# A selective-scan layer with a routed FFN: the first sequence in two chunks, and a new order on every engine

## The chip, the cores and the metric

The kernel runs on one core of a Trainium2 chip. The metric is the device time of one execution in microseconds (us). The engines are TensorE (PE; its weight loads are PEld), VectorE (DVE), ScalarE (ACT), GpSimd (POOL) and SyncE (SP), which here only issues DMAs. Each runs its own list of instructions in order and waits on semaphores.

## What is computed

Four sequences of 512 tokens with 128 features go through a state-space layer and then a mixture-of-experts FFN, each on a layer-normed input, with its output layer-normed and added to the residual.

```
# x: (4, 512, 128); D_INNER 256, D_STATE 16, D_CONV 4, DT_RANK 64; 8 experts, top 2, D_FF 256
xs, z = split(layernorm(x) @ W_in)
xc = silu(causal_conv4(xs) + conv_b)                    # per channel, 4 taps
dbl = xc @ W_x                                          # 64 for dt, 16 for B, 16 for C
dt = softplus(dbl[:, :64] @ W_dt + b_dt)
h[t] = exp(dt * A) * h[t-1] + (dt * xc) * B             # per channel and state
y = (sum over states of h * C + xc * D) * silu(z)
x = x + layernorm(y @ W_out)
n = layernorm(x)
comb = softmax over the top 2 of softmax(n @ router + bias)
x = x + layernorm(shared(n) + sum over experts of comb * swiglu(n))   # swiglu: silu(n@G)*(n@U)@Dn
```

## The kernel before

The channels lie on partitions in two halves of 128 and the tokens along the free axis. The recurrence is one `tensor_tensor_scan` on DVE for each state. The 8 x 16 = 128 steps are cut into eight passes (`PASSES`: sequence, halves, first and last tile of 128 tokens). Sequences 0 to 2 have one pass for each half with all 512 tokens; sequence 3 has two passes, each with both halves and 256 tokens, with `carry` handing the state over.

Step m does: ACT `decay` makes exp(dt*A) in a PSUM bank of `da` (L730, a ring of three); POOL `inject` makes `dbx` = u*B for two steps at once (L1080, L1086); DVE `scan` (L905) works in place on `da`, and `weigh` (L926, L929) makes `hc` = h*C; PE `add_states` adds `hc` transposed into `y_ps` (L572), after it has put xc*D there (L568) in the first step of a pass. B and C of a sequence go through a DRAM scratch and come back broadcast to all partitions (`load_bc`, L497), in five pieces.

Ahead of a sequence stands its preparation: `stats_a` and `norm_a` (layer norm, DVE and POOL), a transpose (PE `xn`), a split into a high and a low part (ACT, DVE), the convolution folded into W_in as 24 matmuls on the split parts (`c0a` to `c1b`), the gates (`gate0`, `gate1`), Silu (`conv0`, `conv1`), `dbl`, `dt0` and `dt1`, then Abs and Relu (`abs0`, `abs1`), Exp and Ln (`log`) for softplus, and on POOL `step_sizes` for dt and u = dt*xc. For the first half of sequence 0 DVE does this last part itself (`first_u`).

Behind a sequence, by `BLOCKS`, stand the out projection, two layer norms, the router (`lg`, `sort`, `exp`, `sum`, `gap`, `tanh`, `comb`) and the FFN: 9 FFNs (shared and 8 experts) with units `g` (gate), `u` (up), `down`. A block of 512 tokens has 18 units of `g` and of `u`, each three matmuls of 512 columns (L580), and 9 `down` (L624) of 8 matmuls; a block of 256 tokens has 9 units of `g` and `u`, each six matmuls of 256 columns, and 9 `down` of 4. A matmul in plain f32 shows as two instructions. DVE multiplies a unit's gate by its up part (L939), ACT does the Silu of the gates (L744) and the scaled moves of the down results (L762), and POOL adds them (L1097).

The order of the work is written out by hand as tables of ticks, one for each engine (`PE_TABLE`, `ACT_TABLE`, `DVE_TABLE`, `POOL_TABLE`, `SP_TABLE`). A step is 32 ticks; tick 32*m is step m on its engine, `weigh` is at 32*m + 16, negative ticks come before step 0, and -1000 is never. An entry's place in its tuple is the sequence, block or unit that it works on. The ticks only order instructions on one engine; times come from the waits. All DMAs are issued by SP in one order. PSUM has three banks for `da`, one for `y_ps` and four shared ones, handed out by `BANK_OF_TURN`. The first instructions of SP (L504 to L510) load `x` of sequence 0, `w_in`, `conv_t`, the columns, `w_x` and `w_dt`; the other sequences are loaded behind the first broadcasts (L524, L528).

## Time and profile before

| | us |
|---|---|
| runs (3): lowest, median, highest | 438.74, 439.41, 439.51 |
| the profiled execution, as timed | 441.58 |
| its span, first to last instruction | 439.20 |
| PE, DVE, ACT, POOL busy | 346.4, 331.2, 314.0, 283.2 |

A busy PE is not PE at its peak, since the ends of matmuls are modelled; matmuls that overlap in time count once. The column PEclk is the clock granted to TensorE as a share of 2.4 GHz. In timelines, one row can stand for several equal instructions in a row (x4), and the bracket gives the idle time of the engine before it and what ended it. In the table of stages, the busy columns are PE, PEld, DVE, ACT and POOL, in this order.

### The profile page before, as it was taken

The numbers are of one execution on the slowest core, as the hardware profiler recorded it, in microseconds if no ns is written. First come the engines' busy times: TensorE is split into PE (matmuls) and PEld (weight loads), VectorE is DVE, ScalarE is ACT, GpSimd is POOL, SyncE is SP. The second block draws the span as 40 slices with busy tenths as digits, with TensorE's granted clock in tenths as the row PEclk, the third lists the DMA queues.
The fourth block names the chain that finished last, engine by engine and source line by source line (L and its number), as shares of the span: only waits on it lengthen the run. The fifth ranks groups of instructions, "written<-read, shape, count | busy, mean of one in ns | idle before, by whom it ended". The sixth has DMA issues, their size and how long they took to land.

```text
span 439.2 us, 6347 instructions
## 1 busy us (share of the span) xinstructions
PE 346.4 (79%) x2060; PEld 287.5 (65%) x2060; DVE 331.2 (75%) x610; ACT 314.0 (71%) x550; POOL 283.2 (64%) x293
## 2 busy tenths in 40 slices
PE   1754066869566693989999995899999899989992
PEld 0632054638343562778888874788878788889992
DVE  3138099886999975799999795898899999874421
ACT  2269253668333389479999699899979899975752
POOL 5006189698966657836778766766875678637433
PEclk9995569767665576599999999899999999999998
DMA  3049910227720018045000028440000000000000
GB/s 112 0 166 419 417 70 0 109 82 307 286 97 1 0 64 324 2 191 193 0 1 1 2 101 312 192 193 0 1 2 25 1 0 1 2 26 1 1 12 12
DMA packets 8799, 40.95 MB, mean 93 GB/s; under 512 B 1408, under 2 KB 1984, under 8 KB 5312
## 3 DMA queue, kind: packets, MB, share of 16 engines
q1 hardware_dynamic: 8768, 40.57, 24.3%
q8 instruction: 16, 0.26, 0.2%
q14 instruction: 15, 0.12, 0.1%
HBM read 39.25 MB, written 1.31 MB: 92 GB/s over the span
## 4 chain that ended last, share of the span: by engine, by line
PE 43%; ACT 21%; DVE 13%; issue 8%; DMA 7%; POOL 5%; SPq 2%; POOLq 0%; DVEq 0%; ACTq 0%
PE shared L580 20%; PE shared L624 10%; DVE da L905 8%; PE y_ps L572 6%; DMA x<-x_in 5%; ACT da L730 4%; ACT L730 3%; POOL dbx L1080 3%; ACT L744 3%; ACT ring L744 2%; ACT ffn_one L762 2%; PE shared L652 2%; PE y_ps L568 2%; DMA ring<-conv_t 1%; SPq L497 1%
## 5 line engine op out<-in xcount | busy, mean ns | idle before, releaser
L1080 POOL TENSOR_TENSOR dbx<-u,bc 128x1024 f32<-128x1024 f32 x47 | 111.2, 2369 | 66.7 <-DVE da L905 40.8
L905 DVE TENSOR_TENSOR_SCAN da<-da,dbx 128x512 f32<-128x512 f32 (+1 forms) x128 | 137.5, 1086 | 13.2 <-ACT da L730 13.1
L572 PE MATMUL y_ps<-ident,hc 128*128 128x128 f32 x512 | 93.1, 320 | 55.0 <-DVE hc L926 53.0
L730 ACT ACTIVATE da<-dt,a_neg 128x512 f32<-128x512 f32 (+1 forms) x160 | 91.5, 602 | 53.3 <-DVE hc L926 52.9
L572 PEld LDWEIGHTS y_ps<-ident,hc 128*128 128x128 f32 x512 | 70.0, 163 | 79.1 <-DVE hc L926 66.1
L624 PE MATMUL shared<-down_sb,ring 128*128 128x128 f32 x576 | 74.0, 280 | 1.3 <-ACT gz L852 0.6
L580 PE MATMUL shared<-x2t_hi,ffn_hi 128*128 128x512 f32 (+1 forms) x180 | 71.1, 395 | 4.2 <-ACT ring L744 2.2
L624 PEld LDWEIGHTS shared<-down_sb,ring 128*128 128x128 f32 x576 | 70.4, 195 | 4.6 <-issue 1.8
L926 DVE TENSOR_TENSOR hc<-da,bc 128x512 f32<-128x512 f32 x96 | 66.1, 688 | 9.1 <-PE y_ps L572 6.5
L939 DVE TENSOR_TENSOR ring<-ring,shared 128x512 f32<-128x512 f32 x72 | 49.0, 681 | 26.4 <-PE shared L580 21.6
L580 PE MATMUL shared<-x2t_hi,ffn_lo 128*128 128x512 f32 (+1 forms) x180 | 63.4, 352 | 0.0
L580 PE MATMUL shared<-x2t_lo,ffn_hi 128*128 128x512 f32 (+1 forms) x180 | 63.3, 352 | 0.0
L1097 POOL TENSOR_TENSOR ffn_sum<-ffn_sum,ffn_one 128x512 f32<-128x512 f32 (+1 forms) x40 | 42.5, 1062 | 24.1 <-ACT ffn_one L762 24.0
L744 ACT ACTIVATE ring<-shared 128x512 f32<-128x512 f32 x72 | 41.0, 596 | 15.2 <-PE shared L580 14.3
L1086 POOL TENSOR_TENSOR dbx<-u,bc 128x1024 f32<-128x1024 f32 x16 | 38.1, 2381 | 18.9 <-DVE da L905 18.9
L762 ACT ACTIVATE ffn_one<-shared,comb 128x128 f32<-128x128 f32 x128 | 37.3, 369 | 13.3 <-PE shared L624 13.3
L580 PEld LDWEIGHTS shared<-x2t_hi,ffn_hi 128*128 128x128 f32 x180 | 34.6, 192 | 11.0 <-ACT ring L744 4.2
L730 ACT ACT_TABLE_LOAD x29 | 37.2, 1283 | 1.4 <-DVE dt L1025 0.9
L580 PEld LDWEIGHTS shared<-x2t_hi,ffn_lo 128*128 128x128 f32 x180 | 34.4, 191 | 4.8
L580 PEld LDWEIGHTS shared<-x2t_lo,ffn_hi 128*128 128x128 f32 x180 | 34.6, 192 | 2.4 <-issue 0.2
L744 ACT ACT_TABLE_LOAD x23 | 29.5, 1283 | 3.2 <-PE shared L580 2.8
L905 DVE TENSOR_TENSOR_SCAN da<-da,carry,dbx 128x256 f32<-128x256 f32 x32 | 22.2, 739 | 0.4 <-ACT da L730 0.4
(130 smaller groups left out, 466.2 us busy)
## 6 DMA issues: line engine op xcount, KB each, us to landing
bc<-bc_scratch SPq DMA_DIRECT2D x24, 1024.0 KB, 7.0
bc<-bc_scratch SPq DMA_DIRECT2D x16, 512.0 KB, 6.6
ring<-gate_t SPq DMA_DIRECT2D x1, 1152.0 KB, 17.4
down_sb<-down_t SPq DMA_DIRECT2D x1, 1152.0 KB, 23.1
ring<-up_t SPq DMA_DIRECT2D x1, 1152.0 KB, 5.1
x<-x_in SPq DMA_DIRECT2D x4, 256.0 KB, 20.4
out<-ffn_sum SPq DMA_DIRECT2D x3, 256.0 KB, 2.0
ring<-conv_t SPq DMA_DIRECT2D x1, 512.0 KB, 5.9
```

Of the source, the lines that this page charges most:

```text
L572: final = nc.tensor.matmul(y_ps[:, i * P:(i + 1) * P], hc[:, m % 2, i * P:(i + 1) * P], ident[:], is_transpose=True, start=False, stop=(n ...
L580: final = nc.tensor.matmul(dst, w, v, start=(start and i == 0 and j == 0), stop=(stop and i == len(pairs) - 1 and j == 2))
L624: final = nc.tensor.matmul(ps[:, i * P:(i + 1) * P], ring[:, v % UNIT_RING, at:at + P], down_sb[:, e, k, :], start=(k == 0), stop=(k == 1))
L730: final = nc.scalar.activation(da[m % DA_RING][:, i * size:(i + 1) * size], dt[:, rot(s, c), pass_tokens(p)], ACT.Exp, scale=a_neg[:, c, n ...
L744: nc.scalar.activation(ring[:, v % UNIT_RING, 0:n], at("g", b, q)[:, 0:n], ACT.Silu).then_inc(free_of("g", b, q), 1)
L762: final = nc.scalar.activation(ffn_one[:, j % 2, t, :], ps[:, i * P:(i + 1) * P], ACT.Copy, scale=comb[:, b % 2, t, e - 1:e])
L905: final = nc.vector.tensor_tensor_scan(da[m % DA_RING][:, cols_i], da[m % DA_RING][:, cols_i], dbx[:, m // 2 % 2, m % 2, cols_i], carry[:, ...
L926: nc.vector.tensor_tensor(hc[:, m % 2, :], da[m % DA_RING][:], bc[:, 1, n, :], ALU.mult).then_inc(hc_ready, 1)
L939: nc.vector.tensor_tensor(unit, unit, at("u", b, q)[:, 0:unit_cols(b)], ALU.mult).then_inc(free_of("u", b, q), 1)
L1080: nc.gpsimd.tensor_tensor(dbx[:, m // 2 % 2], u[:, r:r + 1, :].to_broadcast([P, 2, TOKENS]), bc[:, 0, n:n + 2, :], ALU.mult).then_inc(dbx_ ...
L1086: nc.gpsimd.tensor_tensor(dbx[:, m // 2 % 2, :, 0:2 * size].rearrange("p n (c t) -> p n c t", c=HALVES), u[:, rot(s, 0):rot(s, 0) + HALVES ...
L1097: nc.gpsimd.tensor_tensor(ffn_sum[:, b % 2, tl], ffn_sum[:, b % 2, tl], ffn_one[:, (N_EXPERTS * b + e - 1) % 2, tl], ALU.add).then_inc(ffn ...
```

## The change

The first sequence gets two passes with both halves and 256 tokens each, as the last one has. It also becomes two blocks of 256 tokens behind the scan, and two chunks (`CHUNKS`) ahead of it: norm, convolution, gates, `dbl`, step sizes and `bc` loads are done for each chunk, with narrow tiles, both halves in one PSUM bank. The gate and up units of its FFN are the narrow ones.

All of `x` is loaded at the start: the first two tiles first, then `conv_t` ahead of `w_in`, the rest behind `w_dt`. `down_sb` is loaded behind the second chunk's `bc`. The first chunk is normalised by DVE, with POOL only doing the power. The taps are multiplied and split in two pieces. PE does 9 f32 matmuls of the identity with itself once `ident` is there, and 9 more behind the first transposes; they write `y_ps`, which is started anew later. Two Exp of one column make ACT load that table early. Every table of ticks is new, in the same form; in the diff only the rows of the preparation and a few others are shown. In the new order the ticks from 4065 on hold 15 `g`, 17 `u` and 18 `down` on PE, where the old one has 12, 17 and 18. By passes of 512 ticks PE has, from the second pass to the eighth, `g` 7, 6, 3, 5, 10, 15, 11 and `u` 3, 7, 6, 4, 8, 14, 13 and `down` 2, 7, 6, 3, 4, 7, 7 (before, from the fourth to the eighth: `g` 8, 10, 11, 16, 15, `u` 7, 11, 10, 16, 11 and `down` 2, 7, 4, 8, 6). DVE's gate multiplications are 2, 7, 5, 5, 7, 15, 13 (before 5, 11, 9, 17, 12), and 18 in the tail in both.

```diff
-PASSES = ((0, (0,), 0, TILES), (0, (1,), 0, TILES), (1, (0,), 0, TILES), (1, (1,), 0, TILES),
+PASSES = ((0, (0, 1), 0, 2), (0, (0, 1), 2, TILES), (1, (0,), 0, TILES), (1, (1,), 0, TILES),
           (2, (0,), 0, TILES), (2, (1,), 0, TILES), (3, (0, 1), 0, 2), (3, (0, 1), 2, TILES))
 STEPS = len(PASSES) * D_STATE
-BLOCKS = ((0, 0, TILES), (1, 0, TILES), (2, 0, TILES), (3, 0, 2), (3, 2, TILES))
-LAST_PASS = (1, 3, 5, 6, 7)
+BLOCKS = ((0, 0, 2), (0, 2, TILES), (1, 0, TILES), (2, 0, TILES), (3, 0, 2), (3, 2, TILES))
+LAST_PASS = (0, 1, 3, 5, 6, 7)
+CHUNKS = ((0, 0, 2), (0, 2, TILES), (1, 0, TILES), (2, 0, TILES), (3, 0, TILES))
+WARM = 9
...
 PE_TABLE = {
-    "dt1": (-3, 673, 1698, 2692),
-    "gate0": (-2, 321, 801, 2691),
-    "gate1": (-1, 577, 1665, 2721),
-    "xn": (-200, 161, 641, 802),
-    "c0a": (-190, 225, 737, 2529),
-    "c0b": (-180, 226, 738, 2530),
-    "c1a": (-170, 257, 739, 2532),
-    "c1b": (-160, 289, 769, 2535),
-    "y": (513, 1569, 1697, 2275, 2593, 3045, 3590, 4067),
-    "dbl": (-150, 578, 1601, 2628),
-    "dt0": (-140, 674, 1634, 2632),
-    "out": (1633, 2337, 3105, 3650, 4070),
-    "x2": (1793, 2534, 3297, 3813, 4082),
+    "xn": (-200, -8, -3, 962, 1793),
+    "c0a": (-190, -7, 385, 1441, 2369),
+    "c1a": (-180, -6, 417, 1505, 2531),
+    "gate0": (-5, -4, 481, 1633, 2657),
+    "dbl": (-170, -2, 578, 1634, 2659),
+    "dt0": (-160, -1, 641, 1697, 2691),
+    "c0b": (-1000, -1000, 386, 1442, 2401),
+    "c1b": (-1000, -1000, 449, 1537, 2593),
+    "y": (482, 1121, 1569, 2113, 2625, 3045, 3585, 4068),
+    "out": (545, 1154, 2146, 3141, 3713, 4071),
+    "gate1": (-1000, -1000, 577, 1665, 2977),
+    "dt1": (-1000, -1000, 642, 1729, 2753),
+    "x2": (705, 1283, 2370, 3300, 3846, 4082),
...
 ACT_TABLE = {
-    "gate0": (65, 612, 1761, 2913),
-    "split": (257, 258, 289, 321, 611, 641, 642, 737),
-    "xn": (-200, 290, 769, 1890),
-    "conv0": (-190, 609, 1633, 2691),
-    "dbl": (-180, 738, 1697, 2698),
-    "log": (-160, 834, 1796, 2818),
+    "xn": (-200, -1, 68, 1281, 2401),
+    "gate0": (65, 67, 643, 1761, 2817),
+    "conv0": (-190, 66, 641, 1665, 2721),
+    "dbl": (-180, 69, 674, 1763, 2820),
+    "log": (-160, 161, 833, 1889, 2913),
+    "split": (257, 289, 290, 321, 513, 514, 545, 546),
...
 DVE_TABLE = {
-    "stats_a": (-210, 145, 625, 754),
-    "xn": (-200, 241, 753, 2322),
-    "x2": (1841, 2625, 3378, 3889, 4091),
+    "stats_a": (-210, -3, -1, 849, 1682),
+    "xn": (-200, -2, 401, 1361, 2385),
+    "x2": (769, 1345, 2449, 3377, 3953, 4091),
     "first_u": (-100,),
...
 POOL_TABLE = {
-    "dt1": (193, 1089, 1921, 2882),
-    "norm_a": (-200, 194, 705, 834),
-    "split": (257, 321, 449, 513, 642, 706, 707, 833),
-    "dt0": (-1000, 961, 1859, 2881),
+    "norm_a": (-1000, 62, 63, 962, 1729),
+    "dt0": (-1000, 193, 898, 1921, 3010),
+    "split": (257, 321, 385, 386, 513, 577, 578, 641),
+    "dt1": (-1000, -1000, 899, 1985, 3012),
...
-            sp.dma_start(x[:, 0], x_in[0]).then_inc(ld_x[0], 16)
-            sp.dma_start(w_in_raw, w_in).then_inc(ld_w_in, 16)
+            sp.dma_start(x[:, 0, 0:2], x_in[0][:, 0:2]).then_inc(ld_first_x, 16)
             sp.dma_start(conv_raw, conv_t.rearrange("(a k) c -> a k c", a=1)
                          .to_broadcast([P, D_CONV, D_INNER])).then_inc(ld_conv, 16)
+            sp.dma_start(w_in_raw, w_in).then_inc(ld_w_in, 16)
             sp.dma_start(col_sb[:], cols).then_inc(ld_cols, 16)
             sp.dma_start(w_x_sb[:], w_x).then_inc(ld_w_x, 16)
             sp.dma_start(w_dt_sb[:], w_dt).then_inc(ld_w_dt, 16)
+            sp.dma_start(x[:, 0, 2:], x_in[0][:, 2:]).then_inc(ld_x[0], 16)
+            for i in range(1, SEQS):
+                sp.dma_start(x[:, i], x_in[i]).then_inc(ld_x[i], 16)
             for g in SP_TICKS.span:
-                if (s := SP_TICKS.at("dbl", g)) is not None:
-
-                    wait_free(sp, "dbl", s)
-                    sp.dma_start(bc_scratch[s].rearrange("k n t -> (k n) t"), dbl[DT_RANK:, :]).then_inc(bc_stored, 16)
-                    sp.wait_ge(bc_stored, 16 * (s + 1))
-                    if s == 0:
-                        for j in range(4):
+                if (k := SP_TICKS.at("dbl", g)) is not None:
+
+                    wait_free(sp, "dbl", k)
+                    sp.dma_start(bc_scratch[CHUNKS[k][0], :, :, chunk_cols(k)].rearrange("a n t -> (a n) t"),
+                                 dbl[DT_RANK:, chunk_cols(k)]).then_inc(bc_stored, 16)
+                    sp.wait_ge(bc_stored, 16 * (k + 1))
+                    if k == 0:
+                        for j in range(len(PIECES)):
                             load_bc(0, j)
 
-                        sp.wait_ge(w_in_ready, 2)
+                        sp.wait_ge(w_in_ready, 3)
                         load_ffn(0)
-                        load_bc(0, 4)
-                        sp.dma_start(x[:, 1], x_in[1]).then_inc(ld_x[1], 16)
                         sp.dma_start(w_out_sb[:], w_out).then_inc(ld_w_out, 16)
-                        sp.dma_start(down_sb[:], down_t).then_inc(ld_down, 16)
-                        for i in range(2, SEQS):
-                            sp.dma_start(x[:, i], x_in[i]).then_inc(ld_x[i], 16)
                         sp.dma_start(router_sb[:], router_t).then_inc(ld_router, 16)
                         sp.dma_start(bias_sb[:], bias_r.rearrange("(a e) -> a e", a=1)
                                      .to_broadcast([P, N_EXPERTS])).then_inc(ld_bias, 16)
+                    if k == 1:
+                        for j in range(len(PIECES)):
+                            load_bc(1, j)
+                        sp.dma_start(down_sb[:], down_t).then_inc(ld_down, 16)
...
+            def convolve(k, c, taps):
+                wait_free(pe, "xn", k)
+                first = taps[0] == 0
+                i = 0 if narrow(k) else c
+                ps = take("conv", k, i) if first and c == halves_in(k)[i][0] else at("conv", k, i)
+                n = len(chunk_tiles(k)) * P
+                t0 = CHUNKS[k][1] * P
+                ch = slice(c * P, (c + 1) * P)
+                for tap in taps:
+                    if k == 0 and tap % 2 == 0:
+                        pe.wait_ge(w_in_ready, 1 + tap // 2)
+                    final = three(ps[:, (c - halves_in(k)[i][0]) * n:][:, 0:n],
+                                  [((tap_hi[:, tap, ch], tap_lo[:, tap, ch]),
+                                    (xnt_hi[:, t0 + tap:t0 + tap + n], xnt_lo[:, t0 + tap:t0 + tap + n]))],
+                                  start=(tap == 0), stop=(tap == D_CONV - 1))
+                if taps[-1] == D_CONV - 1 and c == halves_in(k)[i][-1]:
+                    final.then_inc(full_of("conv", k, i), 1)
...
+            def warm_up():
+                for _ in range(WARM):
+                    nc.tensor.matmul(y_ps[:, 0:P], ident[:], ident[:], start=True, stop=True)
+            pe.wait_ge(ident_ready, 1)
+            warm_up()
             for g in PE_TICKS.span:
                 if (m := step_at(g)) is not None:
                     add_states(m)
                 if (p := PE_TICKS.at("y", g)) is not None:
                     pe.wait_ge(gated, p + 1)
                     turn_tiles(take("y", p), y_parts(p)).then_inc(full_of("y", p), 1)
-                if (s := PE_TICKS.at("xn", g)) is not None:
-                    pe.wait_ge(xn_ready, s + 1)
-                    if s == 0:
-                        pe.wait_ge(ident_ready, 1)
-                    turn_tiles(take("xn", s), [xn[:, t, :] for t in range(TILES)]).then_inc(full_of("xn", s), 1)
+                if (k := PE_TICKS.at("xn", g)) is not None:
+                    if k == 0:
+                        pe.wait_ge(first_xn, 1)
+                    else:
+                        pe.wait_ge(xn_ready, k)
+                    turn_tiles(take("xn", k), [xn[:, t, :] for t in chunk_tiles(k)]).then_inc(full_of("xn", k), 1)
+                    if k == 0:
+                        warm_up()
...
             high(gate_w_hi[:], w_in_raw[:, D_INNER:]).then_inc(w_in_hi, 1)
-            act.wait_ge(taps_raw, 1)
-            high(tap_hi[:], tap_raw).then_inc(w_in_hi, 1)
+            for i in range(2):
+                act.wait_ge(taps_raw, i + 1)
+                high(tap_hi[:, 2 * i:2 * i + 2], tap_raw[:, 2 * i:2 * i + 2]).then_inc(w_in_hi, 1)
...
+                        if k == 0:
+                            act.wait_ge(consts_ready, 1)
+                            nc.scalar.activation(r_half[:, 0:1], half_neg[:, 0:1], ACT.Exp)
...
+            def first_norm():
+                tl = slice(0, 2)
+                dve.wait_ge(stats_ready["a"], 1)
+                link(nc.vector.tensor_scalar(minus_mean["a"][:, tl], mv["a"][:, tl, 0], -1.0, None, ALU.mult))
+                dve.wait_ge(first_rs, 1)
+                for t in range(2):
+                    final = nc.vector.tensor_scalar(xn[:, t, :], x[:, 0, t, :], minus_mean["a"][:, t:t + 1],
+                                                    rs["a"][:, t:t + 1], ALU.add, ALU.mult)
+                final.then_inc(first_xn, 1)
+            def split_w_in():
+                dve.wait_ge(ld_w_in, 16)
+                dve.wait_ge(ld_conv, 16)
+                for i in range(2):
+                    taps = slice(2 * i, 2 * i + 2)
+                    nc.vector.tensor_tensor(tap_raw[:, taps], conv_raw[:, taps], w_in_raw[:, 0:D_INNER]
+                                            .rearrange("p (a c) -> p a c", a=1)
+                                            .to_broadcast([P, 2, D_INNER]), ALU.mult).then_inc(taps_raw, 1)
+                for i in range(2):
+                    taps = slice(2 * i, 2 * i + 2)
+                    dve.wait_ge(w_in_hi, 2 + i)
+                    low(tap_lo[:, taps], tap_raw[:, taps], tap_hi[:, taps]).then_inc(w_in_ready, 1)
+            def first_steps():
+                cols_k, n = chunk_cols(0), 2 * P
+                dve.wait_ge(sp_step, 2)
+                for c in range(HALVES):
+                    final = nc.vector.tensor_scalar(dt[:, c, cols_k], at("dt", 0, 0)[:, c * n:(c + 1) * n],
+                                                    b_dt[:, c:c + 1], 0.0, ALU.add, ALU.max)
+                final.then_inc(free_of("dt", 0, 0), 1)
+                wait_free(dve, "dt", 0, 0)
+                dve.wait_ge(sp_ready, 1)
+                both = slice(0, HALVES)
+                nc.vector.tensor_tensor(dt[:, both, cols_k], dt[:, both, cols_k], u[:, both, cols_k],
+                                        ALU.add).then_inc(dt_dve, 1)
+                dve.wait_ge(dt_dve, 1)
+                nc.vector.tensor_tensor(u[:, both, cols_k], dt[:, both, cols_k], xc[:, :, cols_k],
+                                        ALU.mult).then_inc(u_dve, 1)
+                dve.wait_ge(u_dve, 1)
+                dve.wait_ge(bc_loaded[0][0], 16)
+                for i in range(2):
+                    nc.vector.tensor_tensor(half_view(dbx[:, 0, i, :]), u[:, both, cols_k],
+                                            bc[:, 0, i:i + 1, cols_k].to_broadcast([P, HALVES, n]),
+                                            ALU.mult).then_inc(first_dbx, 1)
...
+            pool.wait_ge(stats_ready["a"], 1)
+            link(nc.gpsimd.tensor_scalar(ve["a"][:, 0:2], mv["a"][:, 0:2, 1], EPS, None, ALU.add))
+            nc.gpsimd.tensor_tensor(rs["a"][:, 0:2], ve["a"][:, 0:2], half_neg[:, 0:2], ALU.pow).then_inc(first_rs, 1)
+            pool.wait_ge(ld_cols, 16)
+            for c in range(HALVES):
+                nc.gpsimd.tensor_scalar(d_diag[:, c, :], ident[:], d_par[:, c:c + 1], None, ALU.mult).then_inc(diag_ready, 1)
...
-                if (s := POOL_TICKS.at("norm_a", g)) is not None:
-                    rstd("a", s, slice(0, TILES))
-                    if s >= 1:
-                        wait_full(pool, "xn", s - 1)
-                    normalise("a", xn, s, range(TILES)).then_inc(xn_ready, 1)
-                    if s == 0:
-                        pool.wait_ge(ident_ready, 1)
-                        pool.wait_ge(ld_cols, 16)
-                        for c in range(HALVES):
-                            nc.gpsimd.tensor_scalar(d_diag[:, c, :], ident[:], d_par[:, c:c + 1], None,
-                                                    ALU.mult).then_inc(diag_ready, 1)
+                if (k := POOL_TICKS.at("norm_a", g)) is not None:
+                    rstd("a", k, slice(*CHUNKS[k][1:]))
+                    if k >= 2:
+                        wait_full(pool, "xn", k - 1)
+                    normalise("a", xn, CHUNKS[k][0], chunk_tiles(k)).then_inc(xn_ready, 1)
```

## Rows read from the trace of the kernel before

**Rows 1.** Page, parts 1 and 2: busy time by engine, DMA rate in 40 slices
```profile
PE 346.4 (79%) x2060; PEld 287.5 (65%) x2060; DVE 331.2 (75%) x610; ACT 314.0 (71%) x550; POOL 283.2 (64%) x293
...
GB/s 112 0 166 419 417 70 0 109 82 307 286 97 1 0 64 324 2 191 193 0 1 1 2 101 312 192 193 0 1 2 25 1 0 1 2 26 1 1 12 12
```

**Rows 2.** Busy by stage: window, us, busy per engine (instructions), PEclk, DMA share, GB/s
```profile
0.00:34.36 34.36, 16.10 (x56) 10.84 (x56) 9.70 (x21) 14.49 (x19) 6.50 (x25) 0.97 0.33 104
34.36:77.99 43.63, 21.15 (x98) 15.74 (x98) 31.25 (x42) 22.18 (x31) 31.44 (x22) 0.66 0.54 218
77.99:117.94 39.95, 30.18 (x128) 22.30 (x128) 32.84 (x50) 26.17 (x37) 33.78 (x31) 0.71 0.51 189
117.94:149.06 31.12, 18.47 (x72) 12.80 (x72) 30.46 (x34) 11.06 (x16) 21.88 (x11) 0.55 0.16 65
149.06:200.83 51.77, 41.12 (x202) 32.42 (x202) 39.65 (x74) 39.62 (x59) 32.35 (x33) 0.75 0.34 128
200.83:240.57 39.74, 39.72 (x266) 34.37 (x265) 38.94 (x62) 38.87 (x68) 29.48 (x20) 1.00 0.12 48
240.57:289.87 49.30, 42.91 (x253) 34.84 (x252) 39.41 (x73) 43.15 (x71) 35.50 (x36) 0.97 0.39 145
289.87:345.20 55.33, 53.06 (x353) 46.29 (x352) 49.20 (x126) 51.22 (x104) 38.58 (x41) 1.00 0.09 35
345.20:390.27 45.07, 42.53 (x300) 37.86 (x300) 42.52 (x89) 41.72 (x88) 30.86 (x36) 1.00 0.01 2
390.27:439.20 48.93, 41.14 (x343) 40.01 (x341) 17.21 (x47) 25.54 (x63) 22.81 (x45) 0.96 0.03 11
```

**Rows 3.** Timeline, DVE in p0: start, us, operation, idle before and releaser
```profile
54.39 0.87 DVE L885 BATCH_NORM_STATS2 bn_a<-x 128x6 f32<-128x128 f32 x4 [10.70 <-DMA x<-x_in]
```

**Rows 4.** The chain that ended last: start, us, what (x is instructions)
```profile
12.38 8.59 PE shared L580 x24
...
32.71 21.66 DMA x<-x_in
...
79.33 2.07 PE y_ps L568 x8
```

**Rows 5.** Timeline of the start up to the first scan
```profile
7.61 1.44 DVE L1004 TENSOR_TENSOR ring<-ring 128x1024 f32<-128x1024 f32 x1 [2.91 <-DMA ring<-conv_t]
...
21.01 0.69 ACT L847 ACTIVATE xc<-shared,col_sb 128x512 f32<-128x512 f32 x1 [2.42 <-PE shared L580]
...
31.04 0.69 DVE L1027 TENSOR_TENSOR u<-dt,xc 128x512 f32<-128x512 f32 x1
...
33.10 1.23 DVE L905 TENSOR_TENSOR_SCAN da<-da,dbx 128x512 f32<-128x512 f32 x1
```

**Rows 6.** The chain again: FFN pieces at the full rate
```profile
196.96 1.79 PE shared L624 x16
...
200.99 1.39 PE shared L580 x6
...
395.12 1.43 PE shared L580 x12
```

**Rows 7.** Timeline, POOL: the power and the normalising of two tiles
```profile
401.21 0.71 POOL L1105 TENSOR_TENSOR rs_c<-ve_c,half_neg 128x2 f32<-128x2 f32 x1
402.03 0.89 POOL L1113 TENSOR_SCALAR x<-x,minus_mean_c,rs_c 128x128 f32<-128x128 f32 x2
```

**Rows 8.** Timeline, DVE in p7: the pair of half scans of a step
```profile
384.20 1.39 DVE L905 TENSOR_TENSOR_SCAN da<-da,carry,dbx 128x256 f32<-128x256 f32 x2
```

**Rows 9.** Timeline, ACT: an exponential of 512, a table load, pairs of 256
```profile
76.85 0.69 ACT L730 ACTIVATE da<-dt,a_neg 128x512 f32<-128x512 f32 x1 [1.17 <-DVE hc L926]
...
349.63 1.28 ACT L730 ACT_TABLE_LOAD   x1
350.92 1.67 ACT L730 ACTIVATE da<-dt,a_neg 128x256 f32<-128x256 f32 x4
...
369.23 0.87 ACT L730 ACTIVATE da<-dt,a_neg 128x256 f32<-128x256 f32 x2
```

381 lines of the change are left out of this document (200 added, 181 removed), and 43 rows, old and new, of tables (ACT_TABLE, DVE_TABLE, PE_TABLE).

## The prediction

> **What bounds the kernel now.** I read the page first: no engine is over 79% of the span, so the bound changes from stage to stage [rows 1]. A pass is 16 steps of the scan; the second view cuts the span at the first weighing (`hc`) of each of the eight passes, and the reader is to compare, row by row, the length with the busy time of each engine [rows 2]. I call the passes p0 to p7. The first row is the start (34.36 us), the last the tail after p7 (48.93).
> - p2 is 31.12 long with DVE 30.46 busy: bound by DVE alone. A step costs DVE one scan and one weighing.
> - p0 has the same DVE work (31.25) and lasts 43.63. Its gap is one wait: `bn_stats` of the second sequence sits ahead of the next scan in DVE's order and waits 10.70 us for `x` [rows 3]; that DMA is 21.66 us in the chain, being queued behind the big `bc` broadcasts and weights [rows 4].
> - p1, p3 and p5 hold the preparation of the next sequence (convolution, gates, step sizes). They last 7.1, 12.1 and 9.9 us longer than DVE is busy. p3 also begins the FFN.
> - p4, p6, p7 run with DVE, ACT and PE all within 0.9 to 6 us of the length; p6 is PE's (53.06 of 55.33). In the tail PE is busy 41.14 us and works without a break from the last step to the last down projection; about 8 us of closing norm, add and store follow.
>
> So the scan chain sets the time up to p5, and PE from p6 on. A gain in p0 reaches the end only if the FFN work keeps up with it, as every FFN unit not placed by step 127 is paid in the tail.
>
> **1. Start, up to the first scan (33.10 us before).** Convolution began at 12.38 and took 8.59 for 24 matmuls [rows 4]; the last Silu ends at 21.70, `u` starts at 31.04, the scan at 33.10 [rows 5]. DVE's product of taps waited for `conv_t` until 7.61 [rows 5]; issuing that DMA one place earlier and `w_in` behind it leaves both needed, so I keep 7.5 for the start of the product. It is now two pieces, and hi, lo overlap it: (product 1.44 in two, second copy by ACT 0.6, second low part 0.6, `xnt_lo` 0.4) puts the convolution at about 10.7. It has 24 matmuls of 256 columns. At the full rate of 1.43 us for 12 [rows 6] it takes 2.9; at half rate 5.7. Before, the mean spacing was 0.36 against 0.23 at full rate (1.39 for 6 of 512 columns) [rows 6], so most ran at the lower level (1.2 GHz). The idle matmuls (two batches of 9, two instructions each, at most 0.26 each by 8 in 2.07 us [rows 4], so 4.7 a batch) run from about 1.5 to 6 and again behind the transposes to about 10.8: hidden under the wait for the taps, and they keep PE busy, so I take 2.9; the other bound adds 2.8, and it is also what they cost if the cover is gone. Silu of both halves ends at 14.4. From there to `u` before took 10.0; now both PE products and the copy are half as wide (-2.2), one table load is taken off the path by the dummy Exp and one is put beside PE (-1.3), a second Abs and a short wait for that load come back (+0.9): 7.4. `u` is ready at about 22, two `dbx` more on DVE at 23.3.
>
> Here DVE's new order matters. Behind `first_u` and ahead of scan 0 now stand stats of the second chunk (-3), its `xnt_lo` (-2), and stats of the second sequence (-1). The low part waits for a chain over all engines: DVE stats 0.74, POOL's two short ops, `pow` 0.71 and two tiles 0.89 [rows 7] with gaps 2.4, PE and ACT 1.0, DVE 0.4. Then four tiles of stats, 1.25. Behind that wait stands scan 0: **29.4, a gain of 3.7**, not ten.
>
> **2. The rest of p0.** POOL must normalise the four tiles of the second sequence (about 3.5, after DVE's stats) before it may make `dbx` of steps 2 and 3 (2.4): scan 2 starts at 35.4. PE has, ahead of its first `add_states`, the second chunk's 24 convolution matmuls (2.9 to 5.7; PE had been idle, I take 5.1), two gates, four transposes, `dbl`, `dt`; ACT meets two table loads between. That ends near 40, and the weighing of step 2 waits for it. From scan 3 at 40.9 the remaining 13 steps to scan 16 run at 2.03: two scans of 256 cost 1.39 where one of 512 costs 1.23 [rows 5, 8], so 0.17 more than the 1.86 of a step in p2 (31.12 less two gate products of 0.69, by 16). With 1.6 for the log chain and the second `xn`, scan 16 is at 68.9 and its weighing at 70.4, against 77.99. **p0 ends 7.6 earlier.** The x stall itself is gone (all x is queued ahead of the broadcasts; 1 MB more in the queue before the store, but in the second slice, 11 to 22 us, nothing moves [rows 1]), so simply removing it would have given 10.7; the chunk gives 3 of that back. Bounds for this term: -5 (both convolutions slow) to -11. The first chunk's `bc` is half as many bytes, the second's follows at about 38 for use at 68; `down_sb` behind it is first used in p1: all covered.
>
> **3. p1 to p5 (211.9 us, 181.3 of them DVE's) [rows 2].** DVE's load: p1's steps are pairs (16 x 0.17 = +2.7); one more gate multiplication (26 against 25 in the new order, +0.6); two narrow norm-and-router chains for one wide (+0.7, and +1.4 for the extra sort and marks); one group of stats less (-1.2). Together **+4.2**. Idle: 30.6 before. The FFN's first chain moves from p3 to p1, and wide gaps in the order stand between its parts. I take p1 8, p2 3 (0.7 before, now filled like p4), p3 7 (now like p1 before), p4 1, p5 10 (below): 29, **-1.6**. By count of units FFN progress at the end of p5 is equal: 25 gate multiplications of 72 before, 26 after. So the early FFN is not work won, only work spread.
>
> ACT pays for the spreading. Walking both order tables with three sets (Exp; Silu with Tanh; Ln), I count 69 table loads before and 87 after; by pass p1 to p5: 4, 0, 9, 11, 11 before and 9, 12, 9, 8, 13 after. One costs 1.28 us [rows 9]: 18 x 1.28 = 23 us. The exponentials of p0 and p1 add 32 x 0.18 (0.87 for a pair against 0.69) [rows 9] = 5.8. In p1 ACT comes to about 40, in p2 39, in p3 33, in p4 30, in p5 43, against DVE 38.7, 39, 34.6, 40, 34.6. So loads fall mostly into ACT's former idle time, except in p5, where ACT stays the longest: hence the 10 there. The row behind a load shows its next activation at +1.29 [rows 9], with nothing between. The Trainium skill (ScalarE: Activation LUTs, What ACT_TABLE_LOAD costs) gives about 1.28 us and a drain of about 1.38 us on top for every switch. By that rule 18 loads would be about 48 us and this change clearly slower; the trace agrees with the load and shows no drain.
>
> **4. p6, p7 and tail.** From the order: p6 has 29 gates and ups against 32, at 0.70 each (-2.1), and one wide down less (-1.8) [rows 6]: PE -3.9, ACT -1.7; I take **-2.8**. p7: 24 units against 26, 7 wide downs against 6: **+0.4**. Behind step 127 the new order has 32 gates/ups of the narrow kind where the old had 29, and 18 downs both: 3 x 0.71 (half of 1.43) = **+2.1** on PE, which sets the tail.
>
> Sum: -7.6 + 4.2 - 1.6 - 2.8 + 0.4 + 2.1 = -5.3. The profiled run took 441.58 with a span of 439.20; the median of the runs is 439.41. I take the 2.4 around the span and the distance to the median as unchanged: 439.41 - 5.3 = **434.1 us**.
>
> **Rivals.**
> (a) The order fits better than my gaps: more PE work in p1 to p3 raises the clock there (granted 0.71, 0.55, 0.75 before) [rows 2], so the products between `xc` and `dt` halve and p1, p3 lose 4 us of idle each: 434.1 - 8 = 426. For it: p4, same mix, has 0.8 idle. Against: p3 and p5 had 12 and 10.
> (b) Slower: ACT becomes the bound through the 18 loads. Place: p1, p2, p5, where ACT has 39 to 43 us of work. Where ACT had that much before, the pass took 12.2, 0.9, 6.2 and 4.1 longer than ACT was busy (p3 to p6) [rows 2]. If p1, p2, p5 all cost 9 over ACT's load, they take 49, 48, 52 where my terms give 46.7, 42, 44.6: +15.7, less some 5 that p3 and p4, with ACT at 33 and 30, can give back: 444.8. It decides once DVE's idle time in p1 to p5 exceeds the 29 I take by more than the gain of 5.3, so from 34.
> (c) The start gives less and p5 takes it: both convolutions run at half rate, and p5's idle time is 12: p0 -5 in place of -7.6 and +2: 438.7, no change.
> (d) SP's order does not do what it says, since `w_in` now lands behind `conv_t` and late: start +2, else as forecast, 436.1; it lies inside the forecast's own range.
>
> **Chances.** Forecast 0.45 (own range 429 to 438.4), (a) 0.18, (b) 0.27, (c) 0.10 (of it 0.01 on the slower side). A comparison of this kernel tells about 0.2% (0.9 us) from no change. Faster 0.63, same 0.09, slower 0.28. Range: from below (a) to (b): 424 to 446.
>
> **What would show it.** Start: first scan near 29.4, stats of the second chunk behind `u`; scan 2 behind POOL's `dbx`, weighing 2 behind PE. No DVE wait for `x`. Step 16 weighed near 70.4. ACT 87 table loads and busy near 343 us (+23, +6). DVE +7. p2 near 42 with DVE and ACT both near 39. PE between the last weighing and the last down near 43 us. Wrong if DVE's waits for `da` grow in p2, if the tail is shorter (then FFN ran ahead of the order I counted), or if the first scan comes near 23 (then the wait for the second chunk is not where I read it).

## The result, and the profile after

The changed kernel takes **425.48 us** (median of 4 runs, 424.85 to 428.69) against 439.08 us before (4 runs, 437.96 to 439.51): the ratio is 0.9706, with a 95% interval from 0.9660 to 0.9752. That is 13.6 us less; 5.3 were forecast. The profiled execution took 428.69 us with a span of 426.9 us, so it is one of the longer ones; its sum is made against 441.58 and 439.20 of before.

From the page's parts 1 and 2, the busy time that answers to [rows 1], and the clock row (tenths of the full rate in 40 slices):

```profile
PE 347.5 (81%) x2236; PEld 295.6 (69%) x2236; DVE 336.0 (79%) x672; ACT 343.9 (81%) x614; POOL 288.9 (68%) x322
...
PEclk9859558956999979899989999899999999999997
```

Every engine has more work than before (ACT 29.9 us, DVE 4.8 us) in a span that is 12.3 us shorter: waiting has gone, not work. Where it went is seen in the same cut as [rows 2], at the first weighing of each pass: window, length, busy time of PE, PEld, DVE, ACT and POOL, granted clock, DMA share, GB/s.

```profile
0.00:30.24 30.24, 14.74 (x83) 12.82 (x84) 11.97 (x39) 15.35 (x27) 7.77 (x27) 0.81 0.60 174
30.24:69.39 39.15, 28.06 (x128) 21.30 (x128) 31.93 (x66) 26.02 (x52) 30.36 (x22) 0.67 0.68 228
69.39:113.04 43.65, 33.95 (x191) 28.23 (x189) 38.59 (x80) 39.31 (x67) 39.21 (x42) 0.80 0.44 157
113.04:156.14 43.10, 35.40 (x251) 31.81 (x252) 37.96 (x66) 38.24 (x62) 32.13 (x39) 0.92 0.11 42
156.14:191.10 34.96, 30.10 (x193) 24.54 (x192) 33.98 (x46) 32.18 (x46) 27.08 (x20) 0.95 0.52 186
191.10:233.18 42.08, 31.55 (x215) 26.88 (x214) 40.38 (x79) 33.92 (x55) 33.66 (x39) 0.96 0.14 52
233.18:275.06 41.88, 35.91 (x203) 27.35 (x202) 34.01 (x43) 37.69 (x56) 26.74 (x17) 0.96 0.45 159
275.06:329.47 54.41, 50.17 (x331) 42.77 (x329) 47.42 (x125) 50.27 (x101) 37.47 (x40) 1.00 0.10 40
329.47:374.57 45.10, 43.51 (x295) 37.52 (x294) 41.79 (x84) 43.44 (x89) 29.36 (x29) 1.00 0.00 1
374.57:426.90 52.33, 44.10 (x364) 42.40 (x362) 17.97 (x55) 27.46 (x67) 25.09 (x53) 0.95 0.03 11
```

Length minus DVE's busy time is how long DVE, which runs the scans, stands idle. Before, it was 7.1, 0.7, 12.1, 0.8 and 9.9 us in p1 to p5 (30.6 together); now it is 5.1, 5.1, 1.0, 1.7 and 7.9 (20.7). In numbers of the sum:

| term, us | forecast | measured (profile after less before) |
|---|---|---|
| start and p0 | -7.6 | 69.39 - 77.99 = -8.6 |
| p1 to p5, DVE's work | +4.2 | 184.9 - 181.3 = +3.6 |
| p1 to p5, DVE's idle time | -1.6 | 20.7 - 30.6 = **-9.8** |
| p6 | -2.8 | 54.41 - 55.33 = -0.9 |
| p7 | +0.4 | 0.0 |
| tail | +2.1 | 52.33 - 48.93 = +3.4 |
| span | -5.3 | -12.3 |

The start, in the timeline of after: start, us, operation, idle time before it and its releaser (answers to [rows 3] and [rows 5]):

```profile
6.07 2.17 PE L698 MATMUL y_ps<-ident 128*128 128x128 f32 x18
9.72 0.39 PE L623 MATMUL shared<-xnt_hi,tap_hi 128*128 128x256 f32 x1 [1.48 <-DVE xnt_lo L1030]
...
21.06 0.69 DVE L1107 TENSOR_TENSOR u<-dt,xc 128x512 f32<-128x512 f32 x1
21.78 1.29 DVE L1112 TENSOR_TENSOR dbx<-u,bc 128x512 f32<-128x512 f32 x2
...
27.35 0.42 DVE L1030 TENSOR_TENSOR xnt_lo<-shared,xnt_hi 128x256 fp32r<-128x256 f32 x1 [3.59 <-ACT xnt_hi L842]
...
28.88 1.25 DVE L992 TENSOR_TENSOR_SCAN da<-da,dbx 128x256 f32<-128x256 f32 x2
...
39.60 0.16 DVE L1010 COPY carry<-da 128x2 f32<-128x2 f32 x1 [3.31 <-PE y_ps L615]
39.67 0.68 DVE L1016 TENSOR_TENSOR hc<-da,bc 128x512 f32<-128x512 f32 x1
```

`dbx` is ready at 23.1 and the scan runs at 28.88: between them stand the low part of the second chunk, which waits 3.59 us for ACT, and the stats of the second sequence, as forecast. The wait of 10.70 us for `x` is gone from p0.

### The profile page after: what moved, and what is told of

Its sections match the earlier page's. It is cut to its first block, busy times and chain, and to the rows that moved or that the text cites. A ratio compares the mean times of both kernels' runs of the same rounds, so it can differ in the third digit from the quotient of the medians.

```text
span 426.9 us, 6897 instructions
## 1 busy us (share of the span) xinstructions
PE 347.5 (81%) x2236; PEld 295.6 (69%) x2236; DVE 336.0 (79%) x672; ACT 343.9 (81%) x614; POOL 288.9 (68%) x322
## 4 chain that ended last, share of the span: by engine, by line
ACT 47%; PE 21%; issue 12%; POOL 10%; DVE 8%; DMA 1%; POOLq 0%; SPq 0%; ACTq 0%; DVEq 0%
PE shared L623 12%; ACT da L798 11%; ACT L798 8%; ACT L812 6%; ACT ring L812 5%; ACT ffn_one L830 4%; PE shared L691 4%; DVE da L992 4%; POOL dbx L1208 3%; PE y_ps L615 2%; POOL ffn_sum L1219 1%; ACT L870 1%; POOL ffn_lo L1296 1%; ACT u L853 1%; DMA ring<-w_in 1%
## 5 line engine op out<-in xcount | busy, mean ns | idle before, releaser
L992 DVE TENSOR_TENSOR_SCAN da<-da,dbx 128x256 f32<-128x256 f32 (+1 forms) x128 | 118.8, 951 | 7.1 <-ACT da L798 4.4
L798 ACT ACTIVATE da<-dt,a_neg 128x256 f32<-128x256 f32 (+1 forms) x192 | 96.9, 542 | 21.7 <-DVE hc L1013 13.7
L615 PE MATMUL y_ps<-ident,hc 128*128 128x128 f32 x512 | 84.7, 298 | 34.4 <-DVE hc L1016 17.2
L615 PEld LDWEIGHTS y_ps<-ident,hc 128*128 128x128 f32 x512 | 63.5, 151 | 52.4 <-DVE hc L1016 23.8
L623 PE MATMUL shared<-x2t_hi,ffn_hi 128*128 128x256 f32 (+1 forms) x216 | 79.4, 368 | 9.7 <-ACT ring L812 7.7
L691 PEld LDWEIGHTS shared<-down_sb,ring 128*128 128x128 f32 x576 | 70.4, 195 | 12.0 <-issue 6.9
L623 PE MATMUL shared<-x2t_lo,ffn_hi 128*128 128x256 f32 (+1 forms) x216 | 70.7, 327 | 0.0
L623 PE MATMUL shared<-x2t_hi,ffn_lo 128*128 128x256 f32 (+1 forms) x216 | 70.6, 327 | 0.0
L1219 POOL TENSOR_TENSOR ffn_sum<-ffn_sum,ffn_one 128x256 f32<-128x256 f32 (+1 forms) x48 | 44.0, 917 | 26.5 <-ACT ffn_one L830 25.8
L623 PEld LDWEIGHTS shared<-x2t_hi,ffn_hi 128*128 128x128 f32 x216 | 42.9, 198 | 18.7 <-ACT ring L812 12.0
L1013 DVE TENSOR_TENSOR hc<-da,bc 128x512 f32<-128x512 f32 x64 | 44.0, 688 | 6.9 <-PE y_ps L615 5.3
L1016 DVE TENSOR_TENSOR hc<-da,bc 128x512 f32<-128x512 f32 x64 | 43.7, 683 | 1.6 <-PE y_ps L615 0.9
L992 DVE TENSOR_TENSOR_SCAN da<-da,carry,dbx 128x256 f32<-128x256 f32 x64 | 44.5, 741 | 0.3 <-ACT da L798 0.3
```

Source lines behind the costliest of these rows:

```text
L615: final = nc.tensor.matmul(y_ps[:, i * P:(i + 1) * P], hc[:, m % 2, i * P:(i + 1) * P], ident[:], is_transpose=True, start=False, stop=(n ...
L623: final = nc.tensor.matmul(dst, w, v, start=(start and i == 0 and j == 0), stop=(stop and i == len(pairs) - 1 and j == 2))
L691: final = nc.tensor.matmul(ps[:, i * P:(i + 1) * P], ring[:, v % UNIT_RING, at:at + P], down_sb[:, e, k, :], start=(k == 0), stop=(k == 1))
L798: final = nc.scalar.activation(da[m % DA_RING][:, i * size:(i + 1) * size], dt[:, rot(s, c), pass_tokens(p)], ACT.Exp, scale=a_neg[:, c, n ...
L992: final = nc.vector.tensor_tensor_scan(da[m % DA_RING][:, cols_i], da[m % DA_RING][:, cols_i], dbx[:, m // 2 % 2, m % 2, cols_i], carry[:, ...
L1013: nc.vector.tensor_tensor(hc[:, m % 2, :], da[m % DA_RING][:], bc[:, 1, n, :], ALU.mult).then_inc(hc_ready, 1)
```

## The experiments

Theories. **A**: most of what start and p0 give is the earlier load of `x`, and any kernel with it has it. **C** (rival (a) of the prediction): the added PE work raises the clock in p1 to p3, and that gives the idle time back. **D**: the new order on ACT gives it back, since it doesn't leave DVE without exponentials. Each run was compared with the kernel before on its own chip; medians there were 438.6 to 440.8 us.

**e1: the kernel before, with all of x loaded at the start.**

```diff
+            for i in range(1, SEQS):                      # behind w_dt
+                sp.dma_start(x[:, i], x_in[i]).then_inc(ld_x[i], 16)
...
-                        sp.dma_start(x[:, 1], x_in[1]).then_inc(ld_x[1], 16)
...
-                        for i in range(2, SEQS):
-                            sp.dma_start(x[:, i], x_in[i]).then_inc(ld_x[i], 16)
```

> The kernel before with one edit: the three later sequences of x are loaded behind w_dt, ahead of the first store. Theory A (the DMA wait was a stall of its own and the rest follows in time): the 10.70 us wait of bn_stats for x goes, p0 falls from 43.6 to about 33.5 us, and the whole to about 429. Rival B (the later passes give it back, since PE's work sets the end): p0 shorter, but total above 435.

430.12 us (428.99 to 431.24), ratio 0.9785 (0.9727 to 0.9842). Windows of its start and p0:

```profile
0.00:33.64 33.64, 15.02 (x56) 10.08 (x56) 9.48 (x21) 14.49 (x19) 6.92 (x25) 1.00 0.44 129
33.64:67.57 33.93, 22.09 (x98) 16.72 (x98) 31.30 (x42) 22.16 (x31) 30.96 (x22) 0.65 0.65 259
```

p0 falls from 43.63 to 33.93 us. The later passes stay within 0.4 us, but for p3 (50.43 against 51.77), where DVE's wait of 1.5 us for PE's out projection is gone. A few lines of DMA order give 9 of the 13.6 us, and p1 begins earlier (67.57) than in the changed kernel (69.39).

**e3: the changed kernel, with x of sequences 1 to 3 behind `gate_t`.** The two lines of the load stand in the block of `k == 0`.

> The changed kernel with x of sequences 1 to 3 loaded behind gate_t again. The stats of sequence 1 stand ahead of scan 0 in the new order. Theory: they wait until about 38 to 42 us, the first scan comes 9 to 13 us later than 28.9, and the total rises by 9 to 12. Rival: the half size of the first bc loads lets x land by 33, so only 4 us are lost.

439.42 us (435.83 to 440.46), ratio 0.9981 (0.9949 to 1.0013): nothing is left of the gain. The first weighing is at 42.24 instead of 30.24, since stats of the second sequence now stand ahead of the first scan and wait 12.01 us for `x` there. So e1 shows theory A for the order before; e3 shows that the new order can't do without the early load, and not what the load alone is worth in it.

**e2: the changed kernel without the idle matmuls** (`WARM = 0`).

> The changed kernel without the idle matmuls (WARM 0). By the start's rows the first convolution took 2.9 us for 24 matmuls at the full rate. Theory: without them it runs at half rate, 5.1 to 5.7 us, so the first scan comes 2.3 to 2.8 us later and the total rises by 2 to 3 us. Rival: the clock would have been up anyway, or ACT's table load hides the difference: no change.

429.73 us (428.80 to 429.92), ratio 0.9767 (0.9714 to 0.9821). The first weighing is at 33.09, 2.85 later. The convolution begins at the same time (9.71 against 9.72) but takes 5.3 us instead of 3.1, its matmuls starting 0.21 us apart instead of 0.12. The column PEclk reads 1.00 in this stretch of both kernels, so the spacing has to be read here, and not the column. The medians point the same way, but their intervals overlap. In the profile of e2 p2 is 40.91 at clock 1.00, where after has 43.10 at 0.92. Of the difference 2.2 us are DVE's last wait of the pass, for PE, which e2 hasn't: some two us of p2 go with where the clock falls in an execution.

**e6: the kernel before with zero matmuls to hold the clock in p0 to p3.**

```diff
...
+                if m < 64 and 0 < n < D_STATE - 1:      # behind add_states
...
+                    for _ in range(3):
+                        nc.tensor.matmul(y_ps[:, 0:P], zero_w[:], ident[:], start=False, stop=False,
+                                         skip_group_check=True)
```

> The kernel before with three f32 matmuls of a zero tile added into y_ps behind add_states in the steps 1 to 14 of p0 to p3 (they add zero; nothing else changes). Theory C (the idle time in the passes that prepare a sequence came from TensorE at half rate): the granted clock in p1 to p3 rises from 0.55 to 0.75 towards 0.9, p1 and p3 lose 3 to 5 us each, total about 431. Theory D (it came from ACT's order, stretches of work without an exponential in between): clock up, p1 and p3 within 1 us of before, total 438 to 440. Rival E: the fillers delay the sums, total up by 2 to 4.

440.49 us (439.37 to 444.56), ratio 1.0048 (1.0013 to 1.0082). Windows of its p1 and p3:

```profile
78.88:115.98 37.10, 31.00 (x212) 25.97 (x212) 33.02 (x50) 26.18 (x37) 33.32 (x31) 1.00 0.56 204
...
146.85:199.63 52.78, 45.88 (x279) 39.10 (x280) 39.79 (x74) 39.70 (x59) 32.68 (x34) 0.87 0.35 128
```

DVE's waits in its p1 (us in total, times, longest):

```profile
DVE da L912 <- ACT da L737: 3.1, 3, 1.7
DVE hc L933 <- PE y_ps L573: 0.4, 1, 0.4
```

The same waits of p1 in the kernel before:

```profile
DVE hc L926 <- PE y_ps L572: 3.7, 2, 3.3
DVE da L905 <- ACT da L730: 2.8, 1, 2.8
```

At the full rate p1 is 2.85 us shorter, and DVE's wait for PE there all but disappears (3.7 to 0.4). So the clock is worth some 3 us in a pass like p1. p3 gets longer, by 1.0, at 0.87. DVE's waits in p3 of the kernel before were these:

```profile
DVE da L905 <- ACT da L730: 5.2, 2, 3.8
DVE lg L951 <- PE shared L652: 2.0, 1, 2.0
DVE bn_b L885 <- PE shared L710: 1.5, 1, 1.5
DVE bn_c L885 <- POOL x L1187: 1.1, 1, 1.1
DVE ring L939 <- ACT ring L744: 1.0, 1, 1.0
DVE ring L939 <- PE shared L580: 0.8, 2, 0.5
```

5.2 us are for exponentials, 6.4 for links of the first FFN block. That the clock isn't the main cause of the 12.1 us follows from e6 only with a reserve: the filler adds PE work in p3 (45.88 us against 41.12), and p3 didn't reach the full rate. Some of it goes with the clock: with the order before or near it and without filler, p3 took 51.77 and 51.35 us at clock 0.75, 50.95 and 50.43 at 0.79 and 50.15 at 0.82 (before, e13, e9, e1, e11).

**e7: the changed kernel, with the two absolute values and rectifiers of the third sequence just ahead of its logarithm**, as in the order before.

```diff
-    "abs0": (-170, 97, 802, 1825, 2851),
+    "abs0": (-170, 97, 802, 1889, 2851),
-    "abs1": (-1000, -1000, 803, 1826, 2881),
+    "abs1": (-1000, -1000, 803, 1889, 2881),
```

> The changed kernel, ACT's order in p3 alone: Abs and Relu of both halves moved from behind step 57's exponential to just ahead of the log group, behind step 59's, so that Abs, Relu, Exp, load, Ln, load follow without an exponential for the scan between (about 7.3 us). Theory D (idle time comes from stretches of ACT without an exponential that outlast the ring of three): DVE idle in p3 rises from 1.0 to 3 to 5 us, total up by 2 to 4. Theory C (it is the clock): no change in p3, total 425 to 426.

430.29 us (428.94 to 431.36), ratio 0.9759 (0.9719 to 0.9798). p3 is 37.42 instead of 34.96, the other passes are within 1.6 of after. The ratios of the two kernels can't be told apart, but p3 can: it took 34.94 to 34.97 us in the profiles of all seven kernels that have after's order there. DVE's waits in p3, of e7:

```profile
DVE hc L1013 <- PE y_ps L615: 3.1, 2, 2.2
DVE ring L1026 <- PE shared L623: 1.4, 1, 1.4
DVE da L992 <- POOL dbx L1202: 0.4, 1, 0.4
```

and of after:

```profile
DVE hc L1013 <- PE y_ps L615: 2.2, 1, 2.2
DVE da L992 <- POOL dbx L1202: 0.4, 1, 0.4
```

One wait of 2.2 us for `y_ps` ends at the first weighing in both and so belongs to p2; inside p3 DVE waited 0.4 us in after, and in e7 besides 1.0 for PE's states and 1.4 for a gate product, together the 2.4 us that the pass is longer. The size is as theory D had it, the way is another: DVE never waits for an exponential. PE's row, and the windows of PE behind it in e7 and in after, show the way:

```profile
176.79 0.58 PE L623 MATMUL shared<-x2t_hi,ffn_hi 128*128 128x256 f32 x1 [3.38 <-ACT dt L858]
...
176.79:181.22 4.43, 4.43 (x20) 4.43 (x21) 2.33 (x3) 4.38 (x5) 2.30 (x1) 0.50 1.04 414
...
173.00:176.50 3.50, 2.81 (x22) 2.37 (x20) 3.43 (x5) 3.48 (x6) 1.91 (x1) 1.00 0.99 241
```

PE stood 3.38 us for results of ACT that now come later, and then ran 4.43 us at clock 0.50; in after the same gate and up units ran in the last of these windows, at 1.00. Two entries of the order cost 2.5 us, and the order and the clock (theories D and C) can't be told apart here, since the clock fell in the stop that the order made.

e7 shows something else by the way. Its start has the code of after, and yet its first weighing came at 32.37, 2.13 later. `w_in` landed 0.86 us later, the convolution began at 10.58, and from about 12.0 on its matmuls started 0.21 us apart instead of 0.12, at clock 0.50. So the idle matmuls don't hold the full rate in every execution.

**e11: e1 with the softplus of the third sequence broken up in ACT's order**, to see whether the order alone makes p3 long before the change.

```diff
-    "abs1": (67, 833, 1794, 2817),
+    "abs1": (67, 833, 1826, 2817),
...
-    "log": (-160, 834, 1796, 2818),
+    "log": (-160, 834, 1858, 2818),
```

> The kernel of e1_before_x_first with two entries of ACT's order changed for the third sequence: its second absolute value and rectifier from the step-56 group to one step later, and its exponential and logarithm of the softplus two steps later, so that the stretch without a decay is cut in pieces with decays between them. In the kernel before, one decay stood in 9.7 us there and DVE stood still twice, 4.9 us in all, between the weighings of steps 56 and 57, which are 8.1 us apart (with stats between them). Theory D (the order on ACT decides what pass 3 loses, and most of what the changed kernel gains there): the gap falls to some 3 to 5 us, pass 3 from 50.4 to about 47 to 48 us, the time from 430.1 to 427 to 428 us. Rival (the stall there is given by the total of ACT's work or by the late broadcasts, so it comes back some steps later): pass 3 stays within 1 us of 50.4 and the time at 430 us.

429.26 us (428.69 to 430.73), ratio 0.9773 (0.9715 to 0.9831); p3 is 50.15 against 50.43. The rival was right: the stall came back elsewhere. DVE's waits in p3 of e11:

```profile
DVE x2t_lo L942 <- ACT x2t_hi L773: 3.9, 1, 3.9
DVE lg L950 <- PE shared L651: 1.9, 1, 1.9
DVE da L904 <- ACT da L729: 1.5, 1, 1.5
```

The wait of 3.98 us for an exponential that stands in e1 has gone, and 3.9 for `x2t_hi` stand in its place.

**e13: e11 with the wait spread further**, by the order of three engines.

```diff
-    "log": (-160, 834, 1858, 2818),                     # ACT
+    "log": (-160, 834, 1921, 2818),
-    "dt1": (193, 1089, 1921, 2882),                     # POOL
+    "dt1": (193, 1089, 1985, 2882),
-    "dt0": (-1000, 961, 1859, 2881),
+    "dt0": (-1000, 961, 1954, 2881),
```

On DVE `x2` goes from 1841 to 1873, `sort` from 1873 to 1921, and the first `u` from 1889 to 1922.

> The kernel of e11_before_x_first_log_apart, in which the first stall of pass 3 was gone and another of 3.88 us (DVE's x2t_lo waiting for ACT's x2t_hi, which was queued behind the logarithm) stood two steps later, pass 3 being 50.15 us as before. ACT was busy without a gap for 17 us there, and stood idle 1.6 and 2.7 us behind it. Now the exponential and logarithm come behind both that rounding and one more decay (step 60), POOL's two softplus ends two and one steps later than they were, and DVE takes x2t_lo one step later and the router's sort and the first gated product one and a half steps later: no instruction more or less, the same tables plus or minus one, only another order on ACT, DVE and POOL. Theory D2 (pass 3 of the kernel before was long because the order put the norm, the router, the softplus and their waits one behind another in three engines' queues; spread, they fit in the idle time that is there): at least 3 of the 5.8 us of DVE's idle time of pass 3 with them go, pass 3 to 45 to 47 us, time 425 to 426 us. Rival (the changed kernel's pass 3 is short because FFN work went to earlier passes and the load alone decides): pass 3 within 1 us of 50.2, time 429 us.

430.70 us (427.61 to 431.01), ratio 0.9769 (0.9740 to 0.9798); p3 is 51.35, at clock 0.75 where e11 had 0.82. A miss again. DVE's waits in its p3:

```profile
DVE ring L938 <- ACT ring L743: 2.5, 1, 2.5
DVE ring L938 <- PE shared L579: 2.2, 2, 2.0
DVE x2t_lo L942 <- ACT x2t_hi L773: 1.7, 1, 1.7
DVE da L904 <- ACT da L729: 1.5, 1, 1.5
DVE bn_b L884 <- PE shared L709: 1.3, 1, 1.3
DVE bn_c L884 <- POOL x L1186: 1.1, 1, 1.1
DVE lg L950 <- PE shared L651: 0.8, 1, 0.8
```

Of 11.1 us only 1.5 are for an exponential. The rest are the links of one chain, the first FFN block's: stats of `out`, norm, transposes, router, first gate and up. Three orders within the pass leave 50.4, 50.2 and 51.4 us. In the changed kernel no such chain is in p3: its norms and sorts lie in p1 and p2 (ticks 593 to 801 and 1217 to 1362 on DVE), and the next in p4 (from 2241).

**e9: the kernel before with ten more table loads in p2**, where ACT is free 1.2 us in each step.

```diff
+                if m in (34, 37, 40, 43, 46):            # behind the decay
+                    d = (m - 34) // 3
+                    nc.scalar.activation(spare_col[:, d:d + 1], half_neg[:, 0:1], ACT.Silu)
```

> The kernel before with a one-column Silu into a scratch tile behind the decays of steps 34, 37, 40, 43 and 46: five Silu table loads and five loads back to the exponential, ten switches more in pass 2, where ACT has 1.2 us free at each step. Theory (a switch costs the 1.28 us of its row and nothing behind it): three steps then need 3 x 0.69 + 2 x 1.28 + about 0.2 = 4.8 us of ACT against the 5.6 us that three steps take, so pass 2 stays at 31 us and the time within 0.3% of the kernel before. Rival (a switch also drains, 1.38 us behind each load, as the Trainium skill has it): 7.6 us of ACT against 5.6, some 2 us at each of the five, so 7 to 10 us more, 446 to 449 us. The output is that of the reference.

439.86 us (437.06 to 441.48), ratio 1.0001 (0.9969 to 1.0033). ACT's timeline in p2:

```profile
122.70 1.28 ACT L737 ACT_TABLE_LOAD   x1
123.99 0.20 ACT L737 ACTIVATE spare_col<-half_neg 128x1 f32<-128x1 f32 x1
124.20 1.28 ACT L731 ACT_TABLE_LOAD   x1
125.50 1.30 ACT L731 ACTIVATE da<-dt,a_neg 128x512 f32<-128x512 f32 x2
```

The window of the pass:

```profile
116.86:147.98 31.12, 18.48 (x72) 12.80 (x72) 30.46 (x34) 24.15 (x31) 21.87 (x11) 0.55 0.16 65
```

ACT's work in p2 rises from 11.06 to 24.15 us, and the pass is 31.12 as before [rows 2]. The next activation starts 1.29 to 1.30 us behind the start of a load, so the prediction's reading of the row is confirmed. The Trainium skill (ScalarE: Activation LUTs, What ACT_TABLE_LOAD costs) gives a drain of about 1.38 us on top of the load for every switch. By an estimate with that figure, three steps would have held 7.6 us of ACT's work against 5.6 of DVE's, and each of the five places would have lost some 2 us; the pass shows none of it.

**e4: the changed kernel, with stats, norm and copies of the second chunk ahead of `first_u` on DVE and ACT.**

```diff
-    "stats_a": (-210, -3, -1, 849, 1682),               # DVE
-    "xn": (-200, -2, 401, 1361, 2385),
+    "stats_a": (-210, -150, -98, 849, 1682),
+    "xn": (-200, -99, 401, 1361, 2385),
...
-    "xn": (-200, -1, 68, 1281, 2401),                   # ACT
+    "xn": (-200, -155, 68, 1281, 2401),
```

> The changed kernel, DVE's stats of the second chunk ahead of the first step sizes, its high part on ACT directly behind the first log, its low part and the next stats directly behind the first dbx. The chain over POOL and PE then runs while DVE waits for ACT. Theory: scan 0 at about 24.5 in place of 28.9, the weighing of step 2 at about 35.3 in place of 39.7, total 4 to 5 us lower, about 421. Rival: the wait moves to PE's add_states (convolution of the second chunk at half rate) or to the bc loads, and less than 2 us is left.

426.79 us (426.20 to 427.67), ratio 0.9685 (0.9650 to 0.9720), which can't be told from after's 0.9706, though the first weighing is at 26.31, 3.9 earlier. p0 keeps it (38.75 against 39.15), p1 gives it back (47.39 against 43.65). ACT's timeline of e4 shows the place:

```profile
59.07 0.87 ACT L798 ACTIVATE da<-dt,a_neg 128x256 f32<-128x256 f32 x2 [1.76 <-DVE hc L1016]
66.89 1.26 ACT L842 ACTIVATE ffn_hi<-ring 128x576 fp32r<-128x576 f32 x2 [6.95 <-DMA ring<-up_t]
```

`up_t` lands at 66.9, as in after (67.4), and the exponentials queued behind its rounding on ACT wait with it: 6.95 us instead of 3.32. That this is what p1 lost is tested in e10.

**e5: e4 with 18 more idle matmuls (36 instructions) behind the second chunk's transposes.**

```diff
-                    if k == 0:
+                    if k <= 1:
+                        warm_up()
+                    if k == 1:
                         warm_up()
```

> As the one before, and 18 more idle matmuls behind the second chunk's transposes, where PE waits 6 us for its low part. Theory: the second convolution runs in 2.9 in place of 5.1 us, the weighing of step 2 about 2 us earlier still, total another 1 to 2 us lower. Rival: they end after the low part is ready and cost what they save.

427.36 us (426.34 to 429.62), ratio 0.9708 (0.9659 to 0.9758): no difference from e4. The weighing of step 2 comes at 34.02 instead of 35.50, and p1 takes it, being 48.53 long. There ACT waits 9.0 us for `up_t`, which lands no earlier (67.5).

**e10: e4 with `down_t` loaded behind `up_t`, and e12: the changed kernel with that alone.**

```diff
                         for j in range(len(PIECES)):
                             load_bc(1, j)
-                        sp.dma_start(down_sb[:], down_t).then_inc(ld_down, 16)
...
                     sp.wait_ge(ffn_w_ready, SPLITS // 2)
                     load_ffn(1)
+                    sp.dma_start(down_sb[:], down_t).then_inc(ld_down, 16)
```

> The kernel of e4_after_chunk_early with down_t's load (1,152 KB) moved from ahead of up_t's to right behind it. In e4 the scans began 3.9 us earlier, yet ACT then waited 6.95 us for up_t at 66.9 (3.3 us in the changed kernel), so the end of pass 1 was where it had been. Theory F (the start's gain is lost because up_t lands at 67 whatever the start, being in the queue with down_t and the second chunk's broadcasts): up_t lands in some 8 us instead of 11.5, near 63.5, the wait falls from 7 to about 3.5 us, and passes 0 and 1 together from 86.1 to about 83 us: span about 422.5, time about 423.5 us. Rival G (the wait in ACT's queue is covered, and pass 1 is long for another reason, ACT's own work in it or the second sequence's norm): passes 0 and 1 stay at 86 us and the time at 426.8 us.

> The changed kernel with down_t's load moved behind up_t's and nothing else. ACT waited 3.3 us there for up_t (67.4). Theory F (up_t lands late because of down_t and the broadcasts in the same queue): up_t lands up to 3 us earlier, and passes 0 and 1 (82.8 us) shorten by 1 to 3 us: time 423 to 424.5 us. Rival G (the wait is covered by the four decays ready ahead): 425.5 us, no change.

e10: **423.83 us** (423.34 to 425.41), ratio 0.9645 (0.9586 to 0.9703), the lowest of all; ACT's row of it:

```profile
63.84 1.26 ACT L842 ACTIVATE ffn_hi<-ring 128x576 fp32r<-128x576 f32 x2 [3.28 <-DMA ring<-up_t]
```

`up_t` is there at 63.8 (63.5 expected), and p0 and p1 together take 82.3 us instead of 86.1 (83 expected); p1 alone falls from 47.39 to 43.58, and every other stage is within 0.5 us of e4. So the profiles show it. The times agree but don't prove it: the kernel before took 438.6 us on the chip of e10 and 440.83 on that of e4, and the intervals of the two ratios overlap. e12: 425.77 us (425.41 to 426.98), ratio 0.9693 (0.9637 to 0.9748), which can't be told from after. In its profile ACT's wait is 0.59 and p0 and p1 are 79.5 us against 82.8. That isn't evidence: the profiled execution of after is 3.2 us above its median, and e7, with `down_t` where after has it, shows a wait of 0.48 and 80.9 us.

## Why the prediction was wrong

**Start and p0: right.** The convolution ran at the full rate (24 matmuls started from 9.72 to 12.57; forecast 10.7 to 13.6), `u` was ready at 21.75 (22), scan 0 at 28.88 (29.4), weighing 2 at 39.67 behind PE (near 40), weighing 16 at 69.39 (70.4). The gain of 8.6 is near the 7.6 taken. One slip has no effect: the three loads of `x` moved ahead are 256 KB each, 0.75 MB and not 1 MB. The stall on `x` was rightly seen as the main part: e1 alone has 10.4 us at the same point. The two bounds for the idle matmuls (0 and 2.8) are met at the upper one: e2 gives 2.85, though e7 lost 2.13 with them in place. So the 2.9 us taken for the convolution were right for the profiled execution, and not for every one.

**p1 to p5, load: right.** DVE +3.6 (+4.2; over the whole span +4.8, where the signs named +7), ACT busy 343.9 (343). The trace has 88 table loads against 70, where the tables gave 87 and 69: 18 more, as counted. Rival (b), ACT as the bound, did not come about: the 18 loads fell into ACT's idle time, as e9 shows for ten.

**p1 to p5, idle time: the step that failed.** The prediction "took" 8, 3, 7, 1 and 10 us (29) and measured were 5.1, 5.1, 1.0, 1.7 and 7.9 (20.7). That is 8.2 us, where the profile's sum as a whole was off by 7.0: the other terms nearly cancel. The largest miss is p3, "now like p1 before". p1's 7.1 us before were mostly two waits: 3.7 for PE, of which 3.3 went when e6 raised the clock, and 2.8 for an exponential. Neither is fixed by the preparation as such. In p3 of after the clock is 0.95 where p1 had 0.71, DVE waits 0.4 us for `dbx` and not once for PE or for an exponential; e7 shows that the place of two ACT entries is worth 2.5 us there. So the price was copied from a pass of which the clock and the order, the two things that the change alters, set the price.

The other half of it was "the early FFN is not work won, only spread". That holds for work, but not for waits: p1 to p3 together carried 19.9 us of idle time before and 11.2 now. With the first block's chain in the pass of the third sequence's preparation p3 had 12.1 us of idle time, and without it 1.0; the narrow chains cost p2 4.5 more and p1 2.0 less. That the collision is the cause rests on exclusion: e1 (earlier `x`), e6 (clock, short of the full rate), e11 and e13 (order inside the pass) leave p3 at 50 to 53 us. No run moved that chain to p2 in the kernel before, so this is argued and not shown. A rival also stands untested: p3 of after has less work of every kind (PE 30.1 us against 41.1, ACT 32.2 against 39.6, DVE 34.0 against 39.7), and no run took the load out without the chain. How far narrow tiles or distance do it stays open too. The other passes missed by less: p1 by 2.9 and p5 by 2.1 downwards, p2 by 2.1 and p4 by 0.7 upwards, and no run takes these misses apart.

**p6, p7, tail.** -0.9 and +3.4 against -2.8 and +2.1: p6 was counted from PE's instructions (busy 53.06 to 50.17, less 2.9), but the pass is no longer PE's, it lasts 4.2 us longer than PE is busy and 4.1 longer than ACT. The tail is PE's, as forecast: from its start to the end of the last down projection 44.5 us against 41.2 (near 43 forecast), 3.3 more where three units more were to cost 2.1. Both errors together are 3.2 us to the other side of p3's, and that they made the miss of the sum smaller is luck.

**Outside the span.** The time around it fell from 2.4 to 1.8, and after's profiled execution is 3.2 above its median where before's was 2.2: 1.6 us more that the prediction took as unchanged. 7.0 and 1.6 make the 8.6 us between 434.1 and 425.48.

**Rivals.** (a) named 426 us, and the time is there, but in part by luck: it took 4 us each from p1 and p3, and against the forecast's 8 and 7 they had 2.9 and 6.0 less, p2 2.1 more. Its mechanism, a higher clock, is right for p1's size (e6: 2.85 us). For p3 the clock did rise (0.75 to 0.95), and e7 shows a stretch where it costs; how much of the 12.1 us it was isn't shown. (c) and (d) didn't occur. The range of 424 to 446 held the time, near its lower end.

## What to carry to other kernels

An idle time that is copied from one pass to another must first be taken apart into its waits, and each wait priced by what the change does to it: the clock there, the order there, the chain that stands in the pass. An order-only fix may come first: issuing the loads of `x` earlier gave 9 of 13.6 us here. And a gain at the start can be lost at the next load that is waited for: in the profiles 3.9 us won at the start were given back in p1 to the wait for `up_t`, until `down_t` was moved behind it.

## What the runs showed that was not expected

- Moving a wait inside a pass moved it in full: 3.98 us for an exponential became 3.88 for a rounding (e11), then 2.5 and 2.2 for gate products beside 1.7 for the rounding (e13), with the pass at 50.4, 50.2 and 51.4 us.
- Idle time in the engine that seems the bound can be the clock of another one: DVE's wait for PE in p1 went from 3.7 to 0.4 us when the granted clock went from 0.71 to 1.00 (e6), and the kernel still got no faster, as p0 took 2.0 and p3 1.0 more.
- An order can cost through the clock: in e7 PE stood 3.38 us for a result of ACT, and its next 4.43 us of matmuls ran at clock 0.50, where after ran them at 1.00.
- The second batch of 18 idle matmul instructions took 2.17 us (the first 3.94), and both cost nothing visible while they saved 2.85 us (e2); with `w_in` 0.86 us later the rate fell in spite of them (e7).
